# Row maxima of an attention kernel: six of eight row tiles as two 64-row products side by side, and the value rows scaled later

## The edit

Row tiles 2 and 5 keep the two 128-row products. The other six are formed by `max_tile`: half 0 of the keys from `qm` and `kk` on rows 0 to 63 and half 1 from `qq` and `kk` on rows 64 to 127, so that the low part of q is left out of the maximum. For this the places of q and k in the projection's output, and of the high and low parts of q and k in `qq` and `kk`, are swapped. The tiles have fixed places: 0, 3 and 6 just before a pair of value tiles, 1, 4 and 7 just behind it, and 2 and 5 half by half between the products of a score tile. VectorE scales a unit's value rows behind the split of the maxima and not ahead of the last two reductions, and subtracts their high part behind the keeping of q and k; ScalarE rounds them after keeping q and k. In the first unit and in the closing part the order on VectorE changes a little.

```diff
@@ def fetch_wqk(h)
-                sp.dma_start(wqk_raw[:, :, 0:DH], wq_heads[:, :, bass.ds(h * DH, DH)]).then_inc(wqk_landed, 16)
-                sp.dma_start(wqk_raw[:, :, DH:2 * DH], wkv_heads[:, :, bass.ds(h * DH, DH)]).then_inc(wqk_landed, 16)
+                sp.dma_start(wqk_raw[:, :, DH:2 * DH], wq_heads[:, :, bass.ds(h * DH, DH)]).then_inc(wqk_landed, 16)
+                sp.dma_start(wqk_raw[:, :, 0:DH], wkv_heads[:, :, bass.ds(h * DH, DH)]).then_inc(wqk_landed, 16)
@@ def copy_q(z)
-                sp.dma_start(qm[z % NS][0:DH, :].bitcast(F32), qq[z % NS][0:DH, :].bitcast(F32)).then_inc(qm_set[z % NS], 16)
+                sp.dma_start(qm[z % NS][0:DH, :].bitcast(F32), qq[z % NS][DH:P, :].bitcast(F32)).then_inc(qm_set[z % NS], 16)
@@ ScalarE: def keep_hi
-                act.copy(qq[s][0:DH, view], src[0:DH, view]).then_inc(q_hi_kept, 1)
-                act.copy(kk[s][DH:P, view], src[DH:P, view]).then_inc(k_hi_kept, 1)
+                act.copy(qq[s][DH:P, view], src[DH:P, view]).then_inc(q_hi_kept, 1)
+                act.copy(kk[s][0:DH, view], src[0:DH, view]).then_inc(k_hi_kept, 1)
@@ ScalarE: the units
-                    if t == 5 and u:
+                    if t == 5 and u == U - 1:
                         keep_o_hi(u - 1)
                     if t == 7 and u + 2 < U:
                         for half in range(NH):
                             keep_hi(u + 2, half)
+                    if t == 7 and 0 < u < U - 1:
+                        keep_o_hi(u - 1)
@@ VectorE: def keep_lo
-                dve.tensor_tensor(qq[s][DH:P, view], src[0:DH, view], qq[s][0:DH, view], ALU.subtract).then_inc(q_lo_kept, 1)
+                dve.tensor_tensor(qq[s][0:DH, view], src[DH:P, view], qq[s][DH:P, view], ALU.subtract).then_inc(q_lo_kept, 1)
...
@@ VectorE: the units
             for u in range(U - 1):
+                if u == 0:
+                    add_bias(0)
                 for m in range(NH * NT):
                     find_max(u + 1, m)
-                    if u == 0 and m in (1, 3, 6, 8, 11, 13):
-                        add_bias((1, 3, 6, 8, 11, 13).index(m))
+                    if u == 0 and m in (1, 5, 6, 10, 12):
+                        add_bias(1 + (1, 5, 6, 10, 12).index(m))
                     if m == 8 and u:
                         weigh(u - 1)
-                    if m == 13 and u:
-                        scale_o(u - 1)
                 split_max(u + 1)
-                if u:
-                    keep_o_lo(u - 1)
+                if u == 0:
+                    add_bias(6)
+                    add_bias(7)
+                else:
+                    scale_o(u - 1)
                 for half in range(NH):
                     if u + 2 < U:
                         keep_lo(u + 2, half)
-                if u == 0:
-                    add_bias(6)
-                    add_bias(7)
+                if u:
+                    keep_o_lo(u - 1)
@@ TensorE
+            def max_tile(v, t):
+                s = v % NS
+                if t == 0:
+                    pe.wait_ge(kk_kept, NH * (v + 1))
+                    pe.wait_ge(q_lo_kept, NH * (v + 1))
+                    pe.wait_ge(k_lo_kept, NH * (v + 1))
+                    pe.wait_ge(qm_set[s], 16 * (v // NS + 1))
+                else:
+                    pe.wait_ge(max_found, NH * (NT * v + t))
+                for half, q in enumerate((qm[s], qq[s])):
+                    rows = slice(half * DH, (half + 1) * DH)
+                    pe.matmul(unit_half(psM, half), q[rows, t * P:(t + 1) * P], unit_half(kk[s][rows, :], half),
+                              start=True, stop=True).then_inc(max_scores, 1)
...
-            GAPS = ((0, 0, 1), (0, 1, 2), (2, 0, 1), (0, 1, 1), (2, 0, 1), (0, 1, 1), (2, 0, 0), (0, 0, 0))
+            BY_HALVES, BEFORE, BEHIND = {2: 2, 4: 5}, {1: 0, 3: 3, 5: 6}, {1: 1, 3: 4, 5: 7}
             for u in range(U):
+                more = u + 1 < U
                 for t in range(NT):
-                    next_max(GAPS[t][0])
                     score_pairs(u, t)
-                    next_max(GAPS[t][1])
+                    if more and t in BY_HALVES:
+                        max_half(u + 1, NH * BY_HALVES[t])
                     score_rest(u, t)
-                    if u == 0 and t < 6:
+                    if u == 0:
                         gate_bias(t)
-                    next_max(GAPS[t][2])
+                    if more and t in BY_HALVES:
+                        max_half(u + 1, NH * BY_HALVES[t] + 1)
+                    if more and t in BEFORE:
+                        max_tile(u + 1, BEFORE[t])
                     if t == 7 and u + 1 < U:
                         turn_max(u + 1)
...
                         if t > 1:
                             pv_tile(u, t - 3)
                             pv_tile(u, t - 2)
+                        if more and t in BEHIND:
+                            max_tile(u + 1, BEHIND[t])
```

More of the change, by code:

```diff
@@ L752, in keep_lo @@
                 dve.wait_ge(q_hi_kept, NH * z + half + 1)
-                dve.tensor_tensor(qq[s][DH:P, view], src[0:DH, view], qq[s][0:DH, view], ALU.subtract).then_inc(q_lo_kept, 1)
+                dve.tensor_tensor(qq[s][0:DH, view], src[DH:P, view], qq[s][DH:P, view], ALU.subtract).then_inc(q_lo_kept, 1)
                 dve.wait_ge(k_hi_kept, NH * z + half + 1)
-                dve.tensor_copy(kk[s][0:DH, view], src[DH:P, view]).then_inc(kk_kept, 1)
-                dve.tensor_tensor(k1[s][0:DH, view], src[DH:P, view], kk[s][DH:P, view], ALU.subtract).then_inc(k_lo_kept, 1)
+                dve.tensor_copy(kk[s][DH:P, view], src[0:DH, view]).then_inc(kk_kept, 1)
+                dve.tensor_tensor(k1[s][0:DH, view], src[0:DH, view], kk[s][0:DH, view], ALU.subtract).then_inc(k_lo_kept, 1)
             for half in range(NH):
@@ L907, in _ @@
             dve.wait_ge(base_fetched, 32)
-            for k in range(2):
-                finish_pair(k)
+            finish_pair(0)
             weigh(U - 1)
+            finish_pair(1)
             finish_pair(2)
-            finish_pair(3)
             dve.wait_ge(last_kept, 1)
             scale_o(U - 1, o_last)
+            finish_pair(3)
             keep_o_lo(U - 1, o_last)
@@ L1225, in _ @@
                         project(u + 2, 1)
-                    if t == 7 and u == 0:
-                        gate_bias(6)
-                        gate_bias(7)
                     if t == 7 and u == U - 1:
```

## The program it belongs to

```python
# B, T, C = 2, 1024, 256;  H, DH, TOPK = 8, 64, 3
x = x + cross_attention(layernorm(x), ctx_1024)
x = layernorm(x)                                   # input of the second block
s = sigmoid(x @ Ws)                                # keep the top 3 of 8, else 0
q = (x @ Wq).reshape(b, t, H, DH).transpose(0, 2, 1, 3)
k, v = ...                                         # from x @ Wkv, same shape
attn = softmax(einsum('bhid,bhjd->bhij', q * DH ** -0.5, k))
out = einsum('bhij,bhjd->bhid', attn, v)
proj = einsum('bhtd,hde->bhte', out, Wo) + bo
return x_before + einsum('bhte,bth->bte', proj, scores)
```

## Where the time went without the edit

| what | us |
|---|---|
| measured, median of 3 runs (range) | 529.67 (526.08 to 531.29) |
| the profiled execution's own time | 530.97 |
| its span in the profile | 529.2 |
| TensorE matmul busy | 486.5 (92%) |
| VectorE busy | 358.4 (68%) |
| GpSimd busy | 285.0 (54%) |
| ScalarE busy | 234.4 (44%) |

### One profiled run, no edit

One profiled execution on the slowest core, in us unless ns is written; L12 is line 12 of the kernel. 1 busy time (PEld: TensorE's weight loads), 2 busy tenths in 40 slices (PEclk: granted clock), 3 DMA queues, 4 the chain that ended last, 5 costly groups with the idle time before them and its releaser, 6 DMA issues.

```text
span 529.2 us, 6406 instructions
## 1 busy us (share of the span) xinstructions
PE 486.5 (92%) x2299; PEld 294.8 (56%) x2299; DVE 358.4 (68%) x632; ACT 234.4 (44%) x325; POOL 285.0 (54%) x159
## 2 busy tenths in 40 slices
PE   2996899986999999979999999979999999999996
PEld 2785667654455555545555555445545555554586
DVE  4927878576577777577766867766777777765632
ACT  3434763333353545344535455434545354536400
POOL 2604012366395767746776769474849585675000
PEclk9988699999999999989999999999999999999999
DMA  8000014420402111211111112101110110340322
GB/s 272 18 1 1 2 40 182 161 80 22 180 21 52 41 31 32 52 21 32 31 50 22 40 21 53 41 22 21 51 41 21 42 41 27 82 134 1 101 89 94
DMA packets 24005, 29.95 MB, mean 57 GB/s; under 512 B 10467, under 2 KB 17158, under 8 KB 23558
## 3 DMA queue, kind: packets, MB, share of 16 engines
q1 hardware_dynamic: 22822, 25.35, 17.2%
q0 software_dynamic: 1152, 4.19, 2.1%
HBM read 16.49 MB, written 8.65 MB: 48 GB/s over the span
## 4 chain that ended last, share of the span: by engine, by line
PE 40%; DVE 35%; DMA 15%; ACT 4%; issue 4%; SPq 2%; DVEq 0%; ACTq 0%
DVE row_max L766 12%; PE psO L1167 9%; DMA wide<-weight_d 9%; PE psM L1034 5%; PE psM L1051 5%; DMA weight_d<-weight 5%; DVE k L757 3%; DVE kk L756 3%; DVE qq L753 3%; PE psS L1137 3%; PE psS L1149 3%; PE psO L1183 3%; DVE weight L836 2%; PE psS L1090 2%; DVE psO L842 2%
## 5 line engine op out<-in xcount | busy, mean ns | idle before, releaser
L461 POOL TENSOR_TENSOR acc<-acc,prob 128x1024 f32<-128x1024 f32 x90 | 214.2, 2380 | 59.8 <-ACT prob L624 53.6
L766 DVE TENSOR_REDUCE row_max<-psM 128x1 f32<-128x512 f32 x256 | 169.6, 688 | 61.1 <-PE psM L1051 57.2
L624 ACT ACTIVATE prob<-psS 128x1024 f32<-128x1024 f32 x128 | 130.8, 1024 | 119.9 <-PE psS L1149 119.3
L1167 PE MATMUL psO<-prob,v_raw 128*64 128x512 f32 x512 | 125.4, 611 | 0.0
L1051 PE MATMUL psM<-kk,qq 128*128 128x512 f32 x256 | 100.0, 424 | 2.1 <-DVE row_max L766 0.8
L1137 PE MATMUL psS<-qq,kk 128*128 128x512 f32 x256 | 82.2, 402 | 0.7 <-ACT xnT L608 0.7
L1149 PE MATMUL psS<-qm,k 66*128 66x512 f32 x256 | 80.8, 396 | 0.0
L1051 PEld LDWEIGHTS psM<-kk,qq 128*128 128x128 f32 x256 | 44.4, 187 | 57.2 <-issue 40.1
L461 POOL TENSOR_TENSOR acc<-prob 128x1024 f32<-128x1024 f32 x15 | 35.3, 2356 | 59.6 <-ACT prob L624 59.6
L1167 PEld LDWEIGHTS psO<-prob,v_raw 128*64 128x64 f32 x512 | 31.4, 137 | 57.0 <-issue 51.1
L1137 PEld LDWEIGHTS psS<-qq,kk 128*128 128x128 f32 x256 | 46.7, 188 | 25.6 <-issue 12.8
(11 more groups left out here) (189 smaller groups left out, 551.7 us busy)
## 6 DMA issues: line engine op xcount, KB each, us to landing
qm<-qq SPq DMA_DIRECT2D x16, 256.0 KB, 2.9
v_d<-xnT POOLq DMA_DIRECT2D x8, 512.0 KB, 3.4
v_raw<-v_d SPq DMA_DIRECT2D x16, 256.0 KB, 2.9
wide<-weight_d SPq DMA_DIRECT2D x32, 128.0 KB, 2.8
x_sb<-in_x_dram SPq DMA_DIRECT2D x4, 512.0 KB, 6.1
base_d<-x_sb SPq DMA_DIRECT2D x1, 2048.0 KB, 6.2
wo_raw<-in_L_ffn_Wo_dram SPq DMA_DIRECT2D x2, 512.0 KB, 5.9
base<-base_d SPq DMA_DIRECT2D x1, 1024.0 KB, 8.4
```

The source lines that it names most:

```text
L461: nc.gpsimd.tensor_tensor(acc[:, u % 2, :], *ins, ALU.add).then_inc(sum_done, 1)
L624: act.activation(prob[:, s % NPB, :], psS[:, s % 2, :], ACT.Exp, scale=SCALE).then_inc(exp_done, 1)
L766: dve.reduce_max(row_max[:, m // NH, m % NH:m % NH + 1], unit_half(psM, m % NH), AX.X).then_inc(max_found, 1)
L1167: mm = pe.matmul(unit_half(psO, u % 2)[half * DH:(half + 1) * DH, :], v_raw[u % NS][:, t, :], unit_half(prob[:, (NT * u + t) % NPB, :], ha ...
```

## A guess before measuring

TensorE's own work was taken as the bound: 24.26 - 1.4 - 1.6 + 3.6 is near 24.8 us a unit, times 15 units about 7 us more, so 536 us, range 520 to 546; slower by over 1% had 0.48.

## Measured

The kernel now needs 2.5% more time.

The changed kernel takes 543.27 us in the median (541.03 to 553.10 in 4 runs) against 529.87 us: a ratio of 1.025, 95% interval 1.017 to 1.033. The run of 553.10 us had a lower granted clock than the others, 0.940, and the ratio leaves it out. So it is slower; whether by 2% or more is not settled. On another chip, in a later job, the same two kernels stood at 546.4 and 536.4 us, a ratio of 1.020 (1.010 to 1.030).

The account below looks back on a forecast made before the run.

Parts of the forecast that it names:

- waits of TensorE for VectorE's reductions, above all behind the weighing: Around tile 5, the weighing (0.85 us and its reciprocal) between two reductions adds some 0.9 us of wait a unit.
- Six products fewer give 1.4 us a unit: Six of sixteen maxima products go if paired 64-row products cost one full product, 0.24 us: 1.4 us a unit saved.
- Waits of 3.6 us in place of 1.6: Each unit: old waits for VectorE, 1.6 us, go; closer coupling of maxima products and reductions adds near 3.6 us.
- The 1.6 us: Old unit's TensorE waits for VectorE: 0.75 us ahead of the turning, the rest at the unit's start.
- The strongest way to the other side: Reductions keep pace, weighing hides, waits stay near 1.6 us: 1.4 us times 15 off, 509 us; faster by over 1%: 0.24.

## Looking back

### Why the prediction held, and where its steps missed

The forecast was 536 us, between 520 and 546, and slower the likeliest; 543.27 us came. The main cause is a wait of TensorE of 1.07 us in every unit, behind a small piece of VectorE's work that stands between two reductions: moved by one reduction, it took 0.89 us off a unit that had grown by 0.95. The direction rests on this mechanism, which was forecast. That the time fell into the range is in part luck: one saving was priced five times too high, the waits twice too high, the added-up unit of 24.86 us makes 9 us in 15 units and not the 7 forecast, and a loss of clock that nobody forecast was partly hidden by losses of the kernel before.

**The main cause, waits of TensorE for VectorE's reductions, above all behind the weighing: right.** The prediction said that the new places put product and reduction close together, and that the weighing (the reciprocal and the product that form the weights of the value rows of the unit before, 1.1 us between the two reductions of tile 4) would add 0.9 us of wait. The trace has the second product of tile 5 waiting 1.07 us in every unit, 14.9 us in 14 times. With the weighing moved one reduction earlier, into a gap in which VectorE is idle while the value products run, and nothing else changed, a unit fell from 25.21 to 24.3 us and the time to 522.9 us, ratio 0.978 (0.969 to 0.987) to the kernel before. In the kernel before the weighing (270.67 to 271.80 us) stood behind the same reduction and held nothing, as TensorE was in a block of value products meanwhile:

```profile
269.84 1.94 PE L1167 MATMUL psO<-prob,v_raw 128*64 128x512 f32 x8
271.71 0.73 PE L1051 MATMUL psM<-kk,qq 128*128 128x512 f32 x2
```

VectorE then waited 0.45 us for TensorE's next product. So this one placement is worth the whole loss. Of the 26.4 us by which the 15 units are shorter with the weighing moved (365.54 against 391.90 us), 11.6 are the shorter unit, 14 the clock, told below, and 0.8 the first two units. The weighing itself is longer than it was, 0.23 and 1.25 us against 0.24 and 0.85, which the prediction took as fixed; in its moved place the product takes 0.43 us, so how much of the gain is the place and how much the length is not separated.

**Six products fewer give 1.4 us a unit: wrong.** The step was that a pair of 64-row products costs what one full product costs, read from the closing projections, where such pairs follow each other. Among 128-row work a pair holds TensorE for 0.43 us. With the six pairs replaced by twelve full products in the same places the unit took 25.49 us against 25.21: the pairs give 0.28 us, not 1.4. Three things take the rest. The three pairs ahead of value blocks save 0.14 us each and not 0.24, as two full products hold TensorE for 0.66 us there and the pair starts 0.08 us later. The three behind value blocks save nothing, because what follows them waits for VectorE's reduction of the first half, 1.28 us from the tile's start with either form; it is the same coupling that the prediction priced elsewhere. And the weighing is 0.16 us longer beside the pairs. That the two of a pair do run side by side was shown by issuing each pair twice: the second pair came 0.34 us after the first and added 0.23 us. So about 0.2 us are paid once at each lone pair, for going over between the forms. The Trainium skill, page "TensorEngine Tiling (Array Packing)", section "Key Properties", states what could be the reason: "Changing tiling mode (not just tile) drains the TensorE". The timeline agrees with it: behind the pair at 290.45 us the next block starts 0.43 us later, while a second pair adds only 0.23 us. No run here separates such a drain from weight loads that nothing hides at the change.

**Waits of 3.6 us in place of 1.6: too high.** At the full clock TensorE stood still for 1.31 us a unit, by the trace, and had for 0.39. The 1.6 us took the idle time of a weight load ahead of the turning, 0.75 us, for a wait of the products, which was 0.31. Of the waits forecast, only the one behind the weighing is a large one in the trace; ahead of the turning, where 0.6 us were forecast, the product does not wait. So the waits grew by 0.92 us and not by 2.0, and TensorE's busy time against the kernel before (23.90 against 23.87 us) did not fall by 1.4 us but not at all: the new order and the new places added what the pairs saved. The two misses are of opposite sign, and left 24.8 us forecast for a unit that takes 25.21. Of the 0.95 us more, the order of the value rows alone brought 0.60 in the kernel before (24.85 against 24.25 us), new places with full products another 0.64, and the pairs took 0.28 back; each of these was measured with the other parts at one setting only.

**What the prediction had nothing of: the clock.** It took 15 units at one length. In the changed kernel the granted clock falls in five of the last 13 units, here in one of the four long ones:

```profile
277.00:296.06 19.06, 17.77 (x73) 8.62 (x72) 13.26 (x21) 9.81 (x14) 11.86 (x5) 1.00 0.11 29
296.06:303.20 7.14, 7.13 (x17) 2.67 (x17) 2.53 (x4) 1.03 (x2) 4.70 (x2) 0.52 0.12 37
```

For 7.1 us it stands at about half, the level of 1.2 GHz, and the fall comes at 296.06 us, right behind the wait for the reduction after the weighing. Such a unit is 3.1 us longer; in the fifth the clock is down for about 3.6 us, and it is 1.6 us longer. In the profile after, the units from the third on hold 13.9 us beyond 13 times 25.21; before, 9.3 us beyond 13 times 24.26. So the clock's cost was largely hidden in the comparison, because the kernel before had losses of its own that the change removed: about 6.5 us in two units in which the split of the maxima ended only with a sum of GpSimd (told at the end), 2.6 us of lower clock in the two units behind them, and about 5 us in the unit from its second turning to its third, where TensorE waited 4.1 us for the bias sums (30.50 us, now 25.51). The new order of the value rows alone, put into the kernel before, removed the first two of these. The sum of it: 13 units at 0.95 us are 12.4 us, the difference of those surpluses 4.6, and the first two units together give 2.9 back, which makes the 14.1 us measured.

That the low clock belongs to the changed kernel and not to a chip is shown: the same kernel on another chip again had four such units, and its four runs a mean clock of 0.944 to 0.959, where the kernel before had 0.962 to 0.974. That it hangs on the wait behind the weighing is likely and not proven. In the units from the third on it is missing where that wait is gone (the weighing moved), shorter (0.6 us, each pair issued twice) and, with full products in place of the pairs, only a little shorter (0.9 against 1.07 us). Where the waits were longer, with the value rows put back in the changed kernel and up to 3.7 us ahead of the turning, the mean clock was 0.919 to 0.938. What the chip weighs there stays open.

**The strongest way to the other side** was 509 us, with the reductions keeping pace and the weighing hidden: a unit of 22.9 us. With the weighing hidden it is 522.9 us and a unit of 24.32, no shorter than the 24.26 of the kernel before, so that nothing of the 1.4 us came. That this time still lies below the 532.4 us of the kernel before on that chip is owed to other things than were forecast. The 15 units are 12.2 us shorter than in the profile of the kernel before: 9.3 us for its long units and the lower clock behind them, 3.7 for the first two, less 0.8 for the thirteen others.

### What to carry to other kernels

A pair of row-tiled products saves little when it stands alone between full ones: group products of one form, or price the pair with the change to it and back, here 0.43 us for a lone pair, where a further one adds 0.23 and two full products take 0.66. Ask of each place, too, whether what follows waits for another engine, since a saving ahead of such a wait is worth nothing. When products are moved closer to the reductions that free their banks, look through the other engine's order for small work between two reductions, since each piece of it now stands on TensorE's path; here one step of one index took the ratio to the kernel before from 1.020 or 1.025 down to 0.978. And read the price of a short VectorE operation from the place where it will stand: beside a long GpSimd operation it was anything from 0.17 to 2.3 us.

### What the runs showed of the hardware

In these traces a small VectorE operation with two SBUF inputs that starts during a GpSimd sum does not end before it. In the kernel before, at one of the two long splits (GpSimd's sum ends at 229.78 us, the split at 229.80):

```profile
227.44 2.34 POOL L461 TENSOR_TENSOR acc<-acc,prob 128x1024 f32<-128x1024 f32 x1 [0.95 <-ACT prob L624]
227.51 2.29 DVE L778 SCALAR_TENSOR_TENSOR max_parts<-top_max,max_parts 128x8 fp32r<-128x8 f32 x1
229.72 0.68 DVE L848 TENSOR_TENSOR o_lo<-psO,o_hi 128x512 fp32r<-128x512 f32 x1
229.86 0.28 PE L1057 MATMUL psM<-ident,max_parts 128*16 128x128 f32 x1 [3.38 <-DVE max_parts L778]
```

The same operation takes 0.17 us elsewhere. So it is with the weighing's product: in the changed kernel it ends at 270.19 us and GpSimd's sum at 270.17. It takes 1.25 us there, 1.1 with full products in place of the pairs, 0.8 with each pair issued twice and 0.43 in its moved place, and in every one of these it ends within 0.1 us of the running sum; the last two in each trace, 0.17 us, run where GpSimd is idle. The Trainium skill, page "SBUF — State Buffer", section "Terms", says of the port pair that the two engines share that it is held for the full instruction and that "the loser fully blocks". These rows agree with it. The split's first operation, with one SBUF input, stretches too: 0.59 us in place of 0.17 with only the order changed, ending at 324.11 us, the sum at 324.08. The reciprocal kept its 0.23 us, and subtractions and reductions that read PSUM kept their 0.69 us beside GpSimd's sums.

TensorE's granted clock fell to half, for 7 us at a time and once for 3.6, in a kernel in which TensorE was busy for 95% of every unit (23.90 of 25.21 us), and did not in the one with full products, at 96% (24.41 of 25.47 us). In the kernel before, at 98%, it fell in these units only behind longer waits: of 3.4 and 3.8 us, for the two long splits, and of 4.1 us, for the bias sums. Which property of the waits decides is not settled here.
